# Moving one step's projections between the two halves of an attention

**Profile.** The page is one execution under the profiler, slowest core; times in us unless marked ns, Lnnn a source line. Parts: engine busy times, 40 slices in busy tenths (PEclk is TensorE's granted clock), DMA queues, the critical chain, the costliest instruction groups (busy, mean ns, idle before and its releaser), DMA issues.

```text
span 375.2 us, 5931 instructions
## 1 busy us (share of the span) xinstructions
PE 357.3 (95%) x1838; PEld 290.3 (77%) x1838; DVE 261.6 (70%) x617; ACT 255.2 (68%) x651; POOL 214.5 (57%) x244
## 2 busy tenths in 40 slices
PE   8999889999799999999999999999999999999993
PEld 7779678788578788879778778879878877887882
DVE  4887778668875976666776885766647875584662
ACT  4674885766878766664998856765896765655652
POOL 4826967216676664404789665314577576666762
PEclk9998999999899999999999999999999999999998
DMA  6920043200074018501300008620310019651000
GB/s 194 288 61 3 1 129 119 63 3 1 0 194 117 9 44 245 157 30 33 108 30 29 2 30 232 148 72 30 97 43 2 28 40 240 177 184 40 26 2 28
DMA packets 27454, 30.74 MB, mean 82 GB/s; under 512 B 3128, under 2 KB 16160, under 8 KB 27424
## 3 DMA queue, kind: packets, MB, share of 16 engines
q1 hardware_dynamic: 26848, 30.24, 28.3%
q10 hardware_dynamic: 576, 0.13, 0.2%
HBM read 28.14 MB, written 2.23 MB: 81 GB/s over the span
## 4 chain that ended last, share of the span: by engine, by line
PE 70%; ACT 12%; DVE 8%; issue 4%; POOL 2%; DMA 2%; SPq 0%; POOLq 0%; DVEq 0%; ACTq 0%
PE SC L692 8%; PE DB L781 6%; PE DB L782 6%; PE DB L787 6%; PE GB L333 6%; PE GB L335 5%; PE UB L333 5%; PE GB L334 5%; PE UB L334 5%; PE UB L335 5%; ACT OT L964 4%; PE SC L590 2%; DMA bv_b<-in_L_attn_bv 2%; PE SC L658 2%; PE SC L623 1%
## 5 line engine op out<-in xcount | busy, mean ns | idle before, releaser
L509 POOL TENSOR_TENSOR H_l<-work,H_h 128x512 fp32r<-128x512 f32 (+1 forms) x111 | 143.1, 1292 | 115.5 <-ACT H_h L1073 93.1
L1073 ACT ACTIVATE H_h<-work 128x512 fp32r<-128x512 f32 (+1 forms) x112 | 70.2, 627 | 18.1 <-DVE work L1471 17.0
L1458 DVE TENSOR_TENSOR work<-UB,WS 128x512 f32<-128x512 f32 x88 | 60.4, 686 | 29.8 <-PE UB L335 29.4
L1079 ACT ACTIVATE GB<-GB 128x512 f32<-128x512 f32 x88 | 51.4, 587 | 29.2 <-PE GB L335 28.6
L1471 DVE TENSOR_TENSOR work<-work,GB 128x512 f32<-128x512 f32 x88 | 60.4, 686 | 7.1 <-issue 3.3
L333 PE MATMUL GB<-Y_h,Wg_h 128*128 128x512 f32 (+1 forms) x112 | 48.0, 428 | 0.4 <-DVE Y_l L1382 0.2
L333 PE MATMUL UB<-Y_h,Wu_h 128*128 128x512 f32 (+1 forms) x112 | 45.0, 402 | 0.9 <-DVE work L1473 0.9
L781 PE MATMUL DB<-H_h,Wd_h 128*128 128x512 f32 (+1 forms) x112 | 45.2, 404 | 0.3 <-ACT OF L1087 0.3
L335 PE MATMUL GB<-Y_h,Wg_l 128*128 128x512 f32 (+1 forms) x112 | 44.8, 400 | 0.0
L782 PE MATMUL DB<-H_h,Wd_l 128*128 128x512 f32 (+1 forms) x112 | 44.5, 398 | 0.0
L787 PE MATMUL DB<-H_l,Wd_h 128*128 128x512 f32 (+1 forms) x112 | 44.4, 396 | 0.0
(11 more groups left out here) (242 smaller groups left out, 682.2 us busy)
## 6 DMA issues: line engine op xcount, KB each, us to landing
WS<-wT_rows SPq DMA_DIRECT2D x32, 256.0 KB, 4.1
WS<-wT_rows SPq DMA_DIRECT2D x16, 224.0 KB, 4.2
WS<-wT_rows SPq DMA_DIRECT2D x16, 192.0 KB, 3.7
WS<-wT_rows SPq DMA_DIRECT2D x16, 160.0 KB, 4.0
WS<-wT_rows SPq DMA_DIRECT2D x16, 128.0 KB, 4.3
out<-X SPq DMA_DIRECT2D x7, 256.0 KB, 2.3
X<-in_L_attn_x SPq DMA_DIRECT2D x3, 512.0 KB, 5.1
WS<-wT_rows SPq DMA_DIRECT2D x16, 96.0 KB, 3.5
```

What stands on the lines that cost most here:

```text
L509: nc.gpsimd.tensor_tensor(H_l[0:r, q, :], H[0:r, q, :], H_h[0:r, q, :].bitcast(F32), ALU.subtract).then_inc(lo_ready, 1)
L1073: nc.scalar.activation(H_h[0:r, k % RING, :], H[0:r, k % RING, :], ACT.Copy).then_inc(hi_ready, 1)
L1079: nc.scalar.activation(GB[s % 3][:, :], GB[s % 3][:, :], ACT.Silu).then_inc(s_ready, 1)
L1458: v.tensor_tensor(TU[:, s % 2, :], UB[s % 2][:, :], WS[:, w, :], ALU.mult).then_inc(u_used, 1)
```

**Starting point.**

| what | us |
|---|---|
| median of three runs | 375.04 |
| lowest, highest | 374.94, 376.79 |
| the profiled execution, its time | 376.95 |
| the profiled execution, its span | 375.2 |
| PE busy | 357.3 (95%) |
| PE weight loads busy | 290.3 (77%) |
| DVE busy | 261.6 (70%) |
| ACT busy | 255.2 (68%) |
| POOL busy | 214.5 (57%) |

**Task.**

```python
x = x + layernorm(attn(layernorm(x)))
x = x + layernorm(ffn(layernorm(x)))

# attn: q = y @ Wq + bq, k = y @ Wk + bk, v = y @ Wv + bv
scores = where(causal, q @ k.T / sqrt(128), -1e30)
e = exp(scores - max(scores over both axes))
o = (e / sum(e over both axes)) @ v

# ffn: softmax over 8 experts, the best two renormalised, plus a shared expert
y = sum_e w[t, e] * ((silu(x @ wg[e]) * (x @ wu[e])) @ wd[e])      # inner width 176
out = y + (silu(x @ swg) * (x @ swu)) @ swd                        # inner width 352
```

**Modification.** PE issues step 10's projections after the first half of the attention and ahead of the second, instead of behind both. On ACT the squares of the second half stand behind the residual squares of the first half, one step later. On POOL the first power of the second half stands behind the second power of the first half. DVE's order is left as it was.

```diff
@@ gpsimd, body
                     if k == at + 2:
                         pow_attention(b, 0)
-                    if k == at + 3:
-                        pow_attention(b, 1)
                     if k == at + 4:
                         pow_ln2(b, 0)
+                        pow_attention(b, 1)
                     if k == at + 6:
                         pow_ln2(b, 1)
@@ tensor, body
                     if last or k not in (at + 1, at + 2):
                         if first and k == PROJECTED:
                             up_projection(f, k)
-                        elif last or k != at + 3 and (not first or k > PROJECTED):
+                        elif last or k not in (at + 3, at + 4) and (not first or k > PROJECTED):
                             projections(f, k)
@@ tensor, body
                     if k == at + 1:
                         attend(b, 0)
                     if k == at + 2:
+                        projections(f, k + 2)
                         attend(b, 1)
@@ scalar, body
                     if k == at + 2:
                         o_squares(b, 0)
-                    if k == at + 3:
-                        o_squares(b, 1)
                     if k == at + 4:
                         x_squares(b, 0)
+                        o_squares(b, 1)
                     if k == at + 5:
                         x_squares(b, 1)
```

**Outcome.** New time over old: 1.0105, so slower.

The kernel after takes 379.04 us (median, 378.90 to 379.69) against 374.99 us (374.90 to 376.79); the ratio is 1.0105, 95% interval 1.0084 to 1.0127. It is slower by 4.05 us.

A forecast was written before the change was run, and what follows sets the result against it. PE was taken to have no slack, with the second half's residual on DVE setting the sequel. Three batches at 1.7 us make 5.1 us, less some slack 4.4 us: 379.4 us forecast, range 375.8 to 382.6.

The forecast's parts named there:

- The second half ends 1.48 us later: Step 10's projections on PE take 1.48 us; placed between the attention's halves, they end the second half that much later.
- x1, the second half's residual on DVE, 2.3 us later: Second batch, DVE: the second half's residual starts at about 183.1 us instead of 180.75, 2.3 us later.
- Residual squares 1.7 us later behind 2.5 us of new idle time on ACT: Second half's residual squares on ACT move from 182.59 to about 184.3 us, with some 2.5 us new idle time ahead.
- PE absorbs 0.7 us over three batches: PE absorbs little of the 1.7 us shift per batch; some slack cuts the three batches' 5.1 us to 4.4 us.
- DVE can't weigh step 11 (its first product) before x1: DVE works in order, so step 11's weighing must wait behind the second half's later residual; no separate size given.
- The first batch's wait for the expert weights,: PE's 2.2 us first-batch wait, for weights DVE computes behind product 12, shrinks by 1 us in the faster case.
- The strongest way to the other side: ACT, 2.7 us of work moved into its idle time, stays ahead; PE's waits shrink: 372.6 us; chance of faster 0.13.

**Why the prediction was right in direction and close in size.**

**The main cause.** Step 10's projections, placed between the halves, end the second half of the attention 1.39 us later. The second half's residual squares (ACT's squares of x once the attention's result has been added) hang on that end, and everything on ACT behind them hangs on the squares, with no slack before PE's next waits. In the second batch the squares came 1.32 us later and PE's down projection, which waits until ACT has emptied the output bank, 1.31 us; the three batches lost 1.40, 1.31 and 1.34 us, together 4.05 us. What shows it is the dose: with the projections moved and every other order as before, PE was delayed by 1.42 us in that batch and the kernel took 4.2 us more by the lowest times; with only the gate projection between the halves it was 0.67 us and 2.1 us.

**The new orders** nearly cancel. With the move, ACT's new order and the second half's power first on POOL, PE was delayed by 0.80 us and the kernel took 377.51 us: ACT's order gives 0.62 us of the 1.42 us back. POOL's order, with that power second, takes 0.51 us of it away again.

**The second half ends 1.48 us later: held.** From the attention's start to the projections behind it, before took 177.69 - 169.65 = 8.04 us and after 178.69 - 169.26 = 9.43 us, 1.39 us more.

**x1, the second half's residual on DVE, 2.3 us later: measured 2.00.** The end of the half gives 1.39 us. The half's squares on ACT start 1.53 us later, so their place behind the first half's residual squares costs only 0.14 us: those ended almost as the attention did. On POOL the power's first instruction starts 1.79 us after the start of these squares instead of 1.32 us, 0.47 us for the first half's second power in front of it.

**Residual squares 1.7 us later behind 2.5 us of new idle time on ACT: measured 1.32 and 2.27 us.** This is the mis-sized term, and most of its error is x1, put 0.3 us too late. Before, ACT reached these squares 0.71 us after x1 had ended (182.59 against 180.75 + 1.13 us); after, it waits for x1 and starts 0.03 us behind it. So ACT's own lateness, which the moved work took away, takes up 0.68 us of x1's 2.00 us. Some 2.7 us of work were moved out of ACT's way, yet from the second half's squares to its residual squares it still takes 4.41 us instead of 4.62 us: the power on POOL and x1 on DVE, hidden under ACT's work before, now set the time.

**PE absorbs 0.7 us over three batches: it absorbed nothing.** 1.32 us at the squares became 1.31 us at PE, and the same to 0.02 us in the other kernels. No row stood behind the 0.7 us. It offset a term that was too long: without it the forecast loss would have been 3 x 1.7 = 5.1 us, and with it 4.4 us, beside 4.05 us measured. That closeness is in part luck.

**DVE can't weigh step 11 (its first product) before x1: true, but not the carrier.** PE did wait 0.31 us for that weighing, a new wait. But PE's later delay follows the squares on ACT and not x1: with the second half's power first on POOL x1 came 1.49 us later than before and PE 0.80 us, and with the projections moved alone x1 came 1.40 us later and PE 1.42 us.

**The first batch's wait for the expert weights,** which the case for a faster kernel had shrink by 1 us: it grew. It went from 2.16 to 2.92 us, and the next wait, ahead of the second norm's transposes, from 0.30 to 1.81 us. Before, PE had worked at a lower clock between the two and so had less to wait for; over the whole stretch the first batch lost 1.40 us, much as the others.

**The strongest way to the other side** was that ACT, relieved by 2.7 us of moved work, would stay ahead of PE. ACT did that work early, but its idle time went from 3.64 us in one piece to 2.60 + 2.27 = 4.87 us in two: 1.23 us more, since the second piece waits for x1.

The Trainium skill's page Perfetto Trace Analysis, section Optimization Strategy, advises to look for the gaps of the engine in question and make the dependencies that end them start sooner. The trace agrees in the reverse: PE's gap ahead of the 96-column up projection went from 0.52 to 0.83 us when the product on DVE that ends it started 1.31 us later, counted from the attention's start.

**What to carry to other kernels.**

An engine's idle time during another engine's long operation invites filling, but what is put into that operation delays its end; compare the idle time that is filled with the wait that opens behind the later end. Where engines work in order, find the one instruction whose start PE follows one to one (here the second half's residual squares on ACT) and price each reordering by the move of that start alone. Work moved out of that engine's way pays only until the next path sets the start: here the power and x1, which take 4.41 us where ACT's own work took 4.62 us. Two parts of a change may need each other: here the new orders without the move cost 9.1 us by the lowest times, more than twice the whole.

**What the runs showed of the hardware.**

PE waits of similar length were followed by different clocks. In the first batch of before, a wait of 2.16 us was followed by matmuls of 0.63 us instead of 0.40 us, and the granted clock was 0.57 from 98.5 to 102.5 us. After the change waits of 2.92 and 1.81 us were followed by matmuls of 0.40 us, with the clock at 1.00. With the second half's power first on POOL nearly the same wait, 2.91 us, was followed by matmuls of 0.63 us; so were those of 3.56 us with the projections moved alone and of 2.89 us with the new orders alone. With the gate projection alone between the halves a wait of 2.85 us was followed by matmuls of 0.39 us at first and of 0.63 us from 1.1 us behind its end on, and a later stretch of that kernel has:

```profile
101.00:105.00 4.00, 3.35 (x10) 2.90 (x11) 3.79 (x15) 2.35 (x5) 2.44 (x3) 0.50 0.15 51
```

A mean of 0.50 is the lower of TensorE's two levels, 1.2 GHz, where 1.00 is 2.4 GHz. It lasted through the next wait here, 0.77 us, and this kernel's first batch took 27.32 us to the 96-column gate projection against 24.91 us in before, 2.41 us more, where its other two batches lost 0.67 and 0.70 us. The Trainium skill's page TensorE: Matmul & The Clock Gate, section What's actually happening, names these two levels and calls the lower one the default, which activity releases; the stretches at 0.50 and at 1.00 agree with the two levels. What decides whether the clock falls behind such a wait isn't settled by these runs.
